# Local-attention layers on eight cores: the four mixes of an item taken in two adjacent pairs over two sets of PSUM banks

## The chip, the cores and the metric

The kernel runs on all 8 cores of one Trainium2 chip. Each core works on 2 of the 16 sequences, with the same program; there is no traffic between cores. The time is that of the slowest core in microseconds, taken on the device; a row of numbers for "the kernel" is the median of several runs. A change of 0.5% is about the least that can be told from none.

## The reference

Two attention blocks come first (causal-mask self-attention, then self- and cross-attention); the change does not touch them. Then six layers follow on x of 16 x 256 x 128, each a windowed attention and a gated feed-forward part:

```python
for i in range(DEPTH):                                   # DEPTH = 6
    x = attn_layer(shift_tokens(x), Wqkv[i], q_scale[i], k_scale[i], Wo[i]) + x
    x = ffn_layer(shift_tokens(x), ln_g[i], ln_b[i], W1[i], b1[i], W2[i], b2[i]) + x

def attn_layer(x, Wqkv, qs, ksc, Wo):                    # 16 heads of 64, windows of 32 tokens
    q, k, v = split(x @ Wqkv)
    q, k = rotate(l2norm(q) * qs), rotate(l2norm(k) * ksc)
    sim = q k^T * 8, each window against itself and the window before, masked
    out = softmax(sim) v
    return out @ Wo
```

`shift_tokens` delays half of the channels by one token.

## The kernel before

A core has 2 sequences and 6 layers, so 12 *items* (`it` = 0 to 11), an item being one layer of one sequence; the even items belong to sequence 0. Each engine has its own program, written out by hand, and the engines meet at semaphores; within an engine the order is the order of the code. Item 0 is written out by itself, items 1 to 11 run in a loop (L1970 on TensorE) in which work of three items is interleaved: the feed-forward part of item `b = it - 1`, the attention of `it`, and the queries and keys of `n = it + 1`.

The rows of item `it` in the order in which TensorE does them. `scores`, `shift` and `turn_probs` for four groups of four heads (a quad) produce softmax probabilities, turned with the keys on the partitions; the turned ones go through the two banks of `p_turn` and ScalarE's `copy_turned` into `prob_t`. When the four are there, four *mixes* follow (`mix(it, v)`, L1856): each multiplies the probabilities of two windows with the inputs of those windows (`xw`; values and output matrix are multiplied into each other once a layer, as `w_vo`). A mix is eight matmuls of 256 columns into the two banks of `p_score`. Each bank is then copied into `y_t` by `copy_mix(it, w)`: ScalarE copies the even w (L1336), VectorE the odd (L1550). Since all four mixes use the same two banks, mix v waits for the copies of mix v-1 (L1859). At the end `attend(it, 0..3)` (L1884) multiplies `y_t` with `w_vo`.

Between the mixes stands work for item n: `turn_windows(n, i)` (L1786) turns the inputs of item n into `p_turn`, from which ScalarE copies them (`copy_windows`, L1313) to `xw`; `project(n, m)` for m = 0 to 7 (L1739 to L1741, six matmuls) makes queries or keys into one of two banks of `p_qk`; `sum_squares(n, m)` (L1783) sums squares over a head. Each projection goes through a chain of engines: ScalarE's `square(n, m)` (L1288), GpSimd's `add_halves(n, m)` (L1164), `sum_squares` on TensorE, ScalarE's `invert_norms` for each two m (logarithm L1298, exponential L1300), and beside it VectorE's `scale(n, m)` (two multiplications, L1510 and L1511), GpSimd's `rotate(n, m)` (L1174), VectorE's `lay(n, m)` (L1521). `project(n, m)` waits for `scale(n, m-2)`, because they share a bank; `scale(n, m)` waits for `square(n, m)`; `rotate(m)` waits for `lay(m-3)`. What `lay` leaves goes by DMA into the pair layout for the scores: keys from SP's queue (L1125), queries from ScalarE's (L1280).

In the even items up to 8 (`prepares`) weights of the next layer are prepared too: `multiply_next_weights(..., 0)` (L229) multiplies value and output matrices into `p_turn`, ScalarE takes the products (`take_next_products`, L236) and later rounds the query and key weights (L199), and GpSimd takes the rest of that rounding (`split_next_weights`, L205). The odd items up to 9 do the second half of the products and the feed-forward weights.

The waits that the change touches: mix v on the copies of mix v-1; `turn_windows(n, 2)` on the copies of the windows; `multiply_next_weights` on the copies of the windows 0 and 1 (`xw_set`), as they leave `p_turn`.

## Time and profile before

| | us |
|---|---|
| median of three runs | 633.09 (630.89, 633.59, 633.09) |
| the profiled execution | 634.36 |
| its span on the slowest core, core 6 | 632.5 |
| spans of the eight cores | 623.5 to 632.5 |

| engine, core 6 | busy us | share of the span |
|---|---|---|
| TensorE matmul (PE) | 584.2 | 92% |
| TensorE weight load (PEld) | 461.1 | 73% |
| VectorE (DVE) | 448.6 | 71% |
| ScalarE (ACT) | 372.4 | 59% |
| GpSimd (POOL) | 329.8 | 52% |

The first 140 us or so belong to the two attention blocks, the layers fill the rest. A row of a timeline gives the start in us, the length, the engine, the line of the kernel, the operation, what it writes and reads, and how many like it were merged (x8); in brackets stands how long the engine was idle before it and who released it. A matmul is pipelined: its length holds its latency, and the next of a row starts after about a third of it. PE and PEld are the same engine's matmuls and weight loads. The profile's time is a single execution of one program; the median of the runs is what the prediction is for.

### The profile page before, as it was taken

The page shows a single profiled execution, that of the slowest core. Times are in us where ns is not written, and L with a number is a line of the kernel's source. Part 1 is how long each engine was busy: PE and PEld are TensorE (multiplying, and loading weights), DVE is VectorE, ACT ScalarE, POOL GpSimd, SP SyncE. Part 2 cuts the span into 40 slices and gives each one's busy share as a digit, 9 for nine tenths or more (in the row PEclk, how much of TensorE's full clock was granted, in tenths as well). Part 3 has the DMA queues.
Part 4 walks back from the last instruction along what each step waited for, and adds up shares of the span by engine and source line. Part 5 has one row for each costly group of instructions (what it writes and reads, how often), then busy time and mean ns, then how long its engine had stood idle before and what let it go on. Part 6 is the DMA issues. An engine that isn't in the chain of part 4 may idle for free. (4 is left out here: it accounts for less than half of the span.)

```text
span 632.5 us, 14625 instructions; the slowest of 8 cores (623.5 to 632.5 us)
## 1 busy us (share of the span) xinstructions
PE 584.2 (92%) x5470; PEld 461.1 (73%) x5470; DVE 448.6 (71%) x904; ACT 372.4 (59%) x730; POOL 329.8 (52%) x314
## 2 busy tenths in 40 slices
PE   8998998978999998979989999899998999999875
PEld 6666675666778787867868788687887878778653
DVE  4577755739895786867869678686786868868622
ACT  3576766636663746637557574666847657475512
POOL 2360000009594772957937777287763977549300
PEclk9799999998899999979999999999999999999997
DMA  8300000015222045130261303513045230402200
GB/s 204 101 3 1 2 2 1 1 36 194 79 67 68 2 114 193 50 85 2 68 238 33 103 1 96 211 42 94 1 117 190 51 86 15 119 3 68 67 1 17
DMA packets 33061, 44.65 MB, mean 71 GB/s; under 512 B 5344, under 2 KB 31968, under 8 KB 32224
## 3 DMA queue, kind: packets, MB, share of 16 engines
q1 hardware_dynamic: 19168, 31.13, 17.4%
q10 hardware_dynamic: 13824, 12.59, 6.0%
q8 instruction: 44, 0.72, 0.5%
q14 instruction: 25, 0.20, 0.1%
HBM read 18.27 MB, written 0.26 MB: 29 GB/s over the span
## 5 line engine op out<-in xcount | busy, mean ns | idle before, releaser
L1164 POOL TENSOR_TENSOR f_sqs<-f_sq 128x256 f32<-128x256 f32 x96 | 78.5, 823 | 150.1 <-ACT f_sq L1288 148.8
L1174 POOL TENSOR_TENSOR f_rot<-f_up,f_vp 128x512 f32<-128x512 f32 x96 | 130.4, 1369 | 19.1 <-DVE f_laid_k L1521 18.7
L1884 PE MATMUL f_plast<-t_y_t,t_w_vo 128*128 128x256 f32 x384 | 90.4, 380 | 0.8 <-ACT t_y_t L1336 0.8
L1181 POOL TENSOR_TENSOR f_prob<-f_prob,f_rden 128x512 f32<-128x512 f32 x48 | 52.5, 1096 | 69.7 <-DVE f_rden L1543 69.7
L1510 DVE TENSOR_TENSOR f_up<-f_pqk,t_straight 128x512 f32<-128x512 f32 x96 | 65.6, 684 | 28.1 <-ACT f_sq L1288 15.3
L1884 PEld LDWEIGHTS f_plast<-t_y_t,t_w_vo 128*128 128x128 f32 x384 | 72.7, 190 | 11.2 <-ACT t_y_t L1336 1.4
L1288 ACT ACTIVATE f_sq<-f_pqk 128x512 f32<-128x512 f32 x96 | 57.1, 596 | 40.0 <-PE f_pqk L1741 36.3
L1739 PE MATMUL f_pqk<-f_xs_hi,t_wqk_hi 128*128 128x256 f32 x192 | 64.4, 336 | 1.1 <-DVE f_vp L1511 1.0
L1511 DVE TENSOR_TENSOR f_vp<-f_pqk,t_crossed 128x512 f32<-128x512 f32 x96 | 65.1, 678 | 0.0
L1783 PE MATMUL f_plast<-f_sqs,t_head_ones 128*128 128x256 f32 x192 | 58.3, 396 | 2.1 <-POOL f_sqs L1164 2.0
L1322 ACT ACTIVATE f_prob<-f_pscore 128x512 f32<-128x512 f32 x48 | 28.8, 599 | 48.0 <-PE f_pscore L1837 47.8
L1866 PE MATMUL f_pscore<-f_prob_t,t_xw 64*128 64x256 f32 x384 | 54.4, 401 | 2.7 <-DVE t_y_t L1550 2.7
L515 ACT ACTIVATE a_prob<-a_ps,a_negmax 128x128 f32<-128x128 f32 (+1 forms) x128 | 47.1, 427 | 16.3 <-DVE a_negmax L669 10.9
L1740 PE MATMUL f_pqk<-f_xs_lo,t_wqk_hi 128*128 128x256 f32 x192 | 54.6, 284 | 0.0
L1521 DVE SCALAR_TENSOR_TENSOR f_laid_k<-f_rn,f_rot 128x512 f32<-128x512 f32 x48 | 42.6, 888 | 16.8 <-ACT f_rn L1300 9.5
L1741 PE MATMUL f_pqk<-f_xs_hi,t_wqk_lo 128*128 128x256 f32 x192 | 54.5, 284 | 0.0
L1828 PE MATMUL f_pscore<-t_k_pairs,t_q_pairs 128*32 128x128 f32 x1536 | 52.1, 279 | 0.0
L1532 DVE TENSOR_REDUCE f_negmax<-f_pscore 128x8 fp32r<-128x512 f32 x48 | 33.1, 689 | 23.8 <-PE f_pscore L1828 23.4
L1866 PEld LDWEIGHTS f_pscore<-f_prob_t,t_xw 64*128 64x128 f32 x384 | 34.0, 186 | 16.1 <-issue 8.0
L1739 PEld LDWEIGHTS f_pqk<-f_xs_hi,t_wqk_hi 128*128 128x128 f32 x192 | 36.5, 190 | 11.7 <-DVE f_vp L1511 7.3
L1828 PEld LDWEIGHTS f_pscore<-t_k_pairs,t_q_pairs 128*32 128x32 f32 x1536 | 43.9, 114 | 0.8
L1538 DVE TENSOR_REDUCE f_den<-f_prob 128x8 f32<-128x512 f32 x48 | 32.5, 678 | 12.7 <-ACT f_prob L1322 12.5
(199 smaller groups left out, 1249.7 us busy)
## 6 DMA issues: line engine op xcount, KB each, us to landing
t_raw<-w_layers SPq DMA_DIRECT2D x6, 2632.0 KB, 11.1
t_k_pairs<-f_laid_k SPq DMA_DIRECT2D x192, 64.0 KB, 2.1
t_q_pairs<-f_laid_q ACTq DMA_DIRECT2D x96, 128.0 KB, 2.2
a_w<-w_attn SPq DMA_DIRECT2D x1, 576.0 KB, 5.1
t_trig<-consts SPq DMA_DIRECT2D x1, 512.0 KB, 6.4
a_x<-x SPq DMA_DIRECT2D x2, 128.0 KB, 3.2
out<-stream SPq DMA_DIRECT2D x1, 256.0 KB, 2.3
a_w<-w_attn SPq DMA_DIRECT2D x1, 196.0 KB, 4.2
```

Of the source, the lines that this page charges most:

```text
L1164: nc.gpsimd.tensor_tensor(out=sqs[:, m % 2], in0=sq[:, m % 2, 0], in1=sq[:, m % 2, 1], op=ALU.add)\
L1174: nc.gpsimd.tensor_tensor(out=rot[:, k % 3], in0=up[:, m % 2], in1=vp[:, m % 2, ::-1, :], op=ALU.add).then_inc(rotated, 1)
L1288: nc.scalar.activation(sq[:, m % 2].rearrange("p a n -> p (a n)"), p_qk[:, m % 2, :], ACT.Square)\
L1510: nc.vector.tensor_tensor(out=up[:, m % 2], in0=src, in1=straight[:, slot, t], op=ALU.mult)
L1511: nc.vector.tensor_tensor(out=vp[:, m % 2], in0=src, in1=crossed[:, slot, t], op=ALU.mult).then_inc(scaled, 1)
L1739: nc.tensor.matmul(out, hi, xs_hi[:], start=True, stop=False)
L1740: nc.tensor.matmul(out, hi, xs_lo[:], start=False, stop=False)
L1741: last = nc.tensor.matmul(out, lo, xs_hi[:], start=False, stop=True)
L1783: nc.tensor.matmul(p_norm[:, t * T:(t + 1) * T], head_ones[:], sqs[:, m % 2, :], start=True, stop=True)\
L1828: last = nc.tensor.matmul(p_score[32 * c:32 * c + 32, j % 2, to].rearrange("p (h k) -> p h k", h=2), q_pairs[:, j, pair, at:at + WINDOW], ...
L1866: last = nc.tensor.matmul(out.rearrange("p (j a n) -> p j a n", j=QUADS, a=2), xw[keys, it % 2, w if odd else w + 2, :], prob_t[keys, :, 2 ...
L1884: last = nc.tensor.matmul(p_att, w_vo[:, layer_of(it) % 2, head, :], y_t[:, head, :], start=(head == 0), stop=(head == HEADS - 1))
```

## The change

`mix_bank(v, odd)` is new: mixes 0 and 2 stay in the two banks of `p_score`, mixes 1 and 3 go into the two banks of `p_turn`. So mix v now waits for the copies of mix v-2. Because `p_turn` also takes the turned windows and the products of the weights, these now wait for copies of the mixes (`mixes_copied`; `mixed_a` and `mixed_v` count ScalarE's and VectorE's copies), and mixes 1 and 3 wait where needed for the copies of turned windows (`windows_turned`). The orders move: on TensorE mix 1 follows mix 0 and mix 3 follows mix 2 directly; the turns of windows 0 to 7 go behind projects 0 and 1; the weights go behind project 5 and its sum of squares. On ScalarE copy 2 goes ahead of squares 0 and 1, copy 6 ahead of square 4. On VectorE copy 3 goes ahead of scales 0 and 1, scale 3 ahead of copy 5, copy 7 ahead of scale 4. In item 0, written out by itself, the orders stay and only the banks and waits change; there too the weights wait for all eight copies. SP's and GpSimd's programs are as before.

```diff
--- before.py
+++ after.py
@@ -1091,8 +1091,12 @@
         LAST = SEQS - 1
         last_tiles = slice(2 * LAST, 2 * LAST + 2)
 
+        def mix_bank(v, odd):
+
+            return p_turn[:, odd, :] if v % 2 else p_score[:, odd, :]
+
         def mix_from(w):
-            return p_score[:, w % 2, :].rearrange("p (w h n) -> p h w n", w=2, n=WINDOW)
+            return mix_bank(w // 2, w % 2).rearrange("p (w h n) -> p h w n", w=2, n=WINDOW)
 
         def mix_to(w):
             odd, at = w % 2, WINDOW * (w - w % 2)
@@ -1451,23 +1455,20 @@
                     round_inputs(n)
                 if attends:
                     copy_mix(it, 0)
+                    copy_mix(it, 2)
                 if makes:
                     square(n, 0)
                     square(n, 1)
                     copy_windows(n, 0)
                     copy_windows(n, 1)
-                if attends:
-                    copy_mix(it, 2)
-                if makes:
                     square(n, 2)
                     invert_norms(n, 0)
                     square(n, 3)
                 if attends:
                     copy_mix(it, 4)
+                    copy_mix(it, 6)
                 if makes:
                     square(n, 4)
-                if attends:
-                    copy_mix(it, 6)
                 if prepares(it):
                     take_next_products(layer_of(it) + 1, 0)
                 if makes:
@@ -1694,22 +1695,21 @@
                     split_inputs(n)
                 if attends:
                     copy_mix(it, 1)
+                    copy_mix(it, 3)
                 if makes:
                     scale(n, 0)
                     scale(n, 1)
-                if attends:
-                    copy_mix(it, 3)
-                if makes:
                     scale(n, 2)
                     lay(n, 0)
+                    scale(n, 3)
                 if attends:
                     copy_mix(it, 5)
                 if makes:
-                    scale(n, 3)
                     lay(n, 1)
+                if attends:
+                    copy_mix(it, 7)
+                if makes:
                     scale(n, 4)
-                if attends:
-                    copy_mix(it, 7)
                 if makes:
                     scale(n, 5)
                     lay(n, 2)
@@ -1783,11 +1783,14 @@
                 nc.tensor.matmul(p_norm[:, t * T:(t + 1) * T], head_ones[:], sqs[:, m % 2, :], start=True, stop=True)\
                     .then_inc(summed, 1)
 
-            def turn_windows(n, i):
+            def turn_windows(n, i, mixes_copied=0):
 
 
                 if i == 0:
                     pe.wait_ge(shifted_in, n + 1)
+                if mixes_copied:
+                    pe.wait_ge(mixed_a, PAIRS_OF_WINDOWS * (n - 1) + mixes_copied)
+                    pe.wait_ge(mixed_v, PAIRS_OF_WINDOWS * (n - 1) + mixes_copied)
                 if i == 2:
                     pe.wait_ge(xw_set, 3 * n + 1)
                 for m in range(4 * i, min(4 * i + 4, WINDOWS + 2)):
@@ -1853,16 +1856,18 @@
                                                ident[:])
                 last.then_inc(turned, 1)
 
-            def mix(it, v):
-
-                if v:
-                    pe.wait_ge(mixed_a, PAIRS_OF_WINDOWS * it + v)
-                    pe.wait_ge(mixed_v, PAIRS_OF_WINDOWS * it + v)
+            def mix(it, v, windows_turned=0):
+
+                if v >= 2:
+                    pe.wait_ge(mixed_a, PAIRS_OF_WINDOWS * it + v - 1)
+                    pe.wait_ge(mixed_v, PAIRS_OF_WINDOWS * it + v - 1)
+                if v % 2 and it + 1 < ITEMS and windows_turned:
+                    pe.wait_ge(xw_set, 3 * (it + 1) + windows_turned)
                 for w in (2 * v, 2 * v + 1):
                     for odd in range(2):
                         keys = slice(64 * odd, 64 * odd + 64)
                         at = WINDOW * (w % 4)
-                        out = p_score[:, odd, 8 * WINDOW * (w % 2):8 * WINDOW * (w % 2 + 1)]
+                        out = mix_bank(v, odd)[:, 8 * WINDOW * (w % 2):8 * WINDOW * (w % 2 + 1)]
                         last = nc.tensor.matmul(out.rearrange("p (j a n) -> p j a n", j=QUADS, a=2),
                                                 xw[keys, it % 2, w if odd else w + 2, :],
                                                 prob_t[keys, :, 2 * (w // 4):2 * (w // 4) + 2, at:at + WINDOW],
@@ -1947,17 +1952,17 @@
             mix(0, 0)
             project(1, 4)
             project(1, 5)
-            mix(0, 1)
+            mix(0, 1, windows_turned=1)
             sum_squares(1, 3)
             project(1, 6)
-            pe.wait_ge(turned_out, 4)
-            turn_windows(1, 1)
+            turn_windows(1, 1, mixes_copied=2)
             mix(0, 2)
             project(1, 7)
             sum_squares(1, 4)
-            mix(0, 3)
+            mix(0, 3, windows_turned=2)
             sum_squares(1, 5)
-            pe.wait_ge(xw_set, 3 + 2)
+            pe.wait_ge(mixed_a, PAIRS_OF_WINDOWS)
+            pe.wait_ge(mixed_v, PAIRS_OF_WINDOWS)
             multiply_next_weights(1, 0)
             attend(0, 0)
             sum_squares(1, 6)
@@ -2018,31 +2023,28 @@
                     pe.wait_ge(exped, QUADS * (it + 1))
                     pe.wait_ge(turned_out, QUADS * (it + 1))
                     mix(it, 0)
+                    mix(it, 1)
                 if makes:
-                    turn_windows(n, 0)
-                    turn_windows(n, 1)
                     project(n, 0)
                     project(n, 1)
-                if attends:
-                    mix(it, 1)
-                if makes:
+                    turn_windows(n, 0, mixes_copied=2)
+                    turn_windows(n, 1, mixes_copied=2)
                     sum_squares(n, 0)
                     project(n, 2)
                     sum_squares(n, 1)
                     project(n, 3)
                 if attends:
                     mix(it, 2)
+                    mix(it, 3, windows_turned=2)
                 if makes:
                     project(n, 4)
                     sum_squares(n, 2)
-                if attends:
-                    mix(it, 3)
-                if prepares(it):
-                    pe.wait_ge(xw_set, 3 * n + 2)
-                    multiply_next_weights(layer_of(it + SEQS), 0)
-                if makes:
                     project(n, 5)
                     sum_squares(n, 3)
+                if prepares(it):
+                    pe.wait_ge(mixed_a, PAIRS_OF_WINDOWS * (it + 1))
+                    pe.wait_ge(mixed_v, PAIRS_OF_WINDOWS * (it + 1))
+                    multiply_next_weights(layer_of(it + SEQS), 0)
                 if attends:
                     attend(it, 0)
                 if makes:
@@ -2053,7 +2055,7 @@
                 if makes:
                     if prepares(it):
                         pe.wait_ge(vo_set, 4 * layer_of(it + SEQS) + 2)
-                    turn_windows(n, 2)
+                    turn_windows(n, 2, mixes_copied=4)
                     project(n, 7)
                     sum_squares(n, 5)
                 if attends:
```

## Rows read from the trace of the kernel before

**Rows 1.** Span and mean granted clock by core, before.

```profile
core 1: 627.8 us, clock 0.975
...
core 6: 632.5 us, clock 0.970
```

**Rows 2.** PE's waits, core 6: releaser, total us, times, longest.

```profile
PE f_pscore L1866 <- DVE t_y_t L1550: 2.7, 3, 0.9
```

**Rows 3.** Timeline, item 3: start, length, engine, line, [idle before <- releaser].

```profile
297.57 1.30 ACT L1288 ACTIVATE f_sq<-f_pqk 128x512 f32<-128x512 f32 x2 [0.80 <-PE f_pqk L1741]
...
298.26 0.69 DVE L1510 TENSOR_TENSOR f_up<-f_pqk,t_straight 128x512 f32<-128x512 f32 x1 [1.17 <-issue]
...
301.71 1.13 PE L1866 MATMUL f_pscore<-f_prob_t,t_xw 64*128 64x256 f32 x8
...
302.78 0.19 PEld L1739 LDWEIGHTS f_pqk<-f_xs_hi,t_wqk_hi 128*128 128x128 f32 x1 [0.33 <-DVE f_vp L1511]
...
303.33 0.68 DVE L1550 COPY t_y_t<-f_pscore 128x512 f32<-128x512 f32 x1
...
303.93 0.67 DVE L1510 TENSOR_TENSOR f_up<-f_pqk,t_straight 128x512 f32<-128x512 f32 x1
...
305.26 0.19 PEld L1739 LDWEIGHTS f_pqk<-f_xs_hi,t_wqk_hi 128*128 128x128 f32 x1 [0.37 <-DVE f_vp L1511]
...
306.50 1.89 PE L1884 MATMUL f_plast<-t_y_t,t_w_vo 128*128 128x256 f32 x8
...
307.74 0.69 DVE L1510 TENSOR_TENSOR f_up<-f_pqk,t_straight 128x512 f32<-128x512 f32 x1
...
310.26 1.60 POOL L1174 TENSOR_TENSOR f_rot<-f_up,f_vp 128x512 f32<-128x512 f32 x1 [0.69 <-DVE f_laid_k L1521]
...
316.87 0.40 PE L1820 MATMUL f_pscore<-t_mask,t_ident_b 128*32 128x256 bf16 x6
```

**Rows 4.** Timeline, item 4, which also multiplies next layer's weights.

```profile
339.04 1.13 PE L1866 MATMUL f_pscore<-f_prob_t,t_xw 64*128 64x256 f32 x8
...
341.48 1.13 PE L1866 MATMUL f_pscore<-f_prob_t,t_xw 64*128 64x256 f32 x8
...
342.42 1.09 PE L229 MATMUL f_pturn<-t_raw 64*128 64x128 f32 x16
...
343.55 1.07 ACT L236 COPY t_w_vo<-f_pturn 128x512 f32<-128x512 f32 x2 [0.34 <-PE f_pturn L229]
...
344.69 1.67 PE L1884 MATMUL f_plast<-t_y_t,t_w_vo 128*128 128x256 f32 x7
...
345.15 0.69 DVE L1510 TENSOR_TENSOR f_up<-f_pqk,t_straight 128x512 f32<-128x512 f32 x1 [0.23 <-ACT f_sq L1288]
...
351.04 0.69 DVE L1510 TENSOR_TENSOR f_up<-f_pqk,t_straight 128x512 f32<-128x512 f32 x1 [1.80 <-ACT f_sq L1288]
...
355.05 0.40 PE L1820 MATMUL f_pscore<-t_mask,t_ident_b 128*32 128x256 bf16 x8
```

**Rows 5.** Timeline, item 11, the last.

```profile
600.65 1.14 PE L1866 MATMUL f_pscore<-f_prob_t,t_xw 64*128 64x256 f32 x8
...
606.73 1.13 PE L1866 MATMUL f_pscore<-f_prob_t,t_xw 64*128 64x256 f32 x8 [0.88 <-DVE t_y_t L1550]
...
608.50 6.77 PEld L1884 LDWEIGHTS f_plast<-t_y_t,t_w_vo 128*128 128x128 f32 x32 [1.04 <-ACT t_y_t L1336]
```

**Rows 6.** Timeline, item 0, written out by hand.

```profile
186.75 0.59 ACT L1336 COPY t_y_t<-f_pscore 128x512 f32<-128x512 f32 x1 [2.12 <-issue]
...
187.39 1.99 PE L1884 MATMUL f_plast<-t_y_t,t_w_vo 128*128 128x256 f32 x8 [0.17 <-ACT t_y_t L1336]
```

**Rows 7.** Timeline, end of item 2 on core 6.

```profile
273.58 0.69 DVE L1521 SCALAR_TENSOR_TENSOR f_laid_k<-f_rn,f_rot 128x512 f32<-128x512 f32 x1 [2.70 <-DMA t_q_pairs<-f_laid_q]
...
273.89 5.35 POOL L205 TENSOR_TENSOR t_wqk_lo<-t_raw,t_wqk_hi 128x1024 fp32r<-128x1024 f32 x2 [1.89 <-ACT t_wqk_hi L199]
...
274.19 2.84 DVE L1521 SCALAR_TENSOR_TENSOR f_laid_q<-f_rn,f_rot 128x512 f32<-128x512 f32 x1
```

2 lines of the change are left out of this document (1 added, 1 removed).

## The prediction

> **What bounds the kernel now.** Times are us of core 6, the slowest, unless said otherwise. I read the cores first [rows 1], then TensorE's waits, then the timelines of an item with and one without weight work, of the last item and of the first. The high busy share of matmuls on the page hides two regimes. In the twelve items the mixes start with the same spacing everywhere, so one item of each kind stands for its kind: item 3 for the six without weight work (1, 3, 5, 7, 9, 10), item 4 for the four with it (2, 4, 6, 8). From `attend(0)` to the next item's scores TensorE runs without a gap: 306.50 to 316.87 is 10.37, 344.69 to 355.05 is 10.36, though item 4 came to this point 0.86 later after its mixes began [rows 3, 4]. What delays `attend(0)` there is delayed in full behind it. Ahead of it, from the first mix on, TensorE stops again and again, and the releaser named is VectorE's `scale` (L1511), not a bank copy: 0.33 ahead of project 4, 0.37 ahead of project 5 [rows 3]. The whole list of waits charges the mixes with 2.7 us in three waits [rows 2], and they are the three of item 11, where nothing stands between the mixes [rows 5].
>
> So the change can take a visible wait away in one item only. In ten others it reorders a stage that VectorE paces: project m waits for scale m-2, scale m for square m, square m for project m.
>
> **The change part by part.** It adds and removes no matmul, copy or DMA. Every copy keeps its size. A mix occupies TensorE 0.94 (341.48 to 342.42) [rows 4]; a copy costs ScalarE 0.59 [rows 6] and VectorE 0.68 [rows 3], where the next VectorE operation starts 0.60 later (303.33 to 303.93).
>
> *Mix 1 with mix 0, and the turns behind projects 0 and 1.* Before, eight turns of 128 columns stand between mix 0 and project 0, and mix 1 behind project 1; they swap places. Project 0 cannot start sooner, since it waits for `split_inputs`. Both blocks hold eight matmuls, so I put the swap at nothing, with its cover in the wait for the layer's output. ScalarE's copy 2 now precedes square 0: 0.59 goes into the 0.80 that it waited for project 0. VectorE's copy 3 goes into the 1.17 that it waited for square 0 [rows 3]. If these covers were gone, 0.6 each would fall on squares and scales, in all ten items. Nor is anything gained: VectorE loses the copy ahead of scale 2, but scale 2 waits for square 2, square 2 for project 2, project 2 for scale 0, and none of these moved. The turns now wait for copies 2 and 3; copy 3 ends at 298.26 - 1.17 + 0.68 = 297.77, while project 1 still runs (square 1 is the second half of the 1.30 from 297.57). The copies of the turns follow square 1 as before, in front of square 2, and mix 3, over 3 us later, is the first to need them.
>
> *Mix 3 with mix 2.* Project 4, behind both mixes, now starts at 301.71 + 1.88 = 303.59 instead of 302.78: 0.8 late, square 4 with it. VectorE meanwhile takes scale 3 in the place of copy 5, 0.60 sooner (303.33 for 303.93), so project 5 is released at 304.65 instead of 305.26. TensorE needs 303.59 plus project 4 and a sum of squares, about 1.2, hence 304.8, and `attend(0)` gains 0.5. That is the upper bound in items without weights. It doesn't last: copies 5 and 7 now both stand ahead of scale 4. From 303.33 to 307.74 VectorE ran seven operations of 0.60, 4.2 of 4.41; scale 5 thus starts 0.2 sooner at best. GpSimd's `rotate(5)` waited 0.69 for `lay(2)`, which follows scale 5 [rows 3], and the last sums of squares wait for GpSimd's halves behind it. So the gain ends between 0.5 and a loss of 0.1, if the 0.8 by which square 4 is late reaches GpSimd; more is excluded, since its 0.69 of waiting ahead of `rotate(5)` takes most of that up. I take 0.25, next to VectorE's 0.2, because two engines must both be early. Six items: 1.5, bounds -0.6 and 3.0.
>
> *Weights behind project 5, after all eight copies.* Before, they followed mix 3 at 342.42 and delayed `attend(0)` by about 1.03. Now project 5 and its sum of squares run first (into the wait), then TensorE waits for VectorE's copy 7. Item 4 runs 37.33 behind item 3 (339.04 against 301.71). Copy 7 is the fourth operation behind scale 3's first: 303.33 + 4 x 0.60 = 305.73, or 343.06, ending at 343.74. Weights from 343.85, `attend(0)` at 344.88 instead of 344.69: 0.2 lost [rows 4]. Queued behind the wait are the weights, `attend(0)`, project 6. ScalarE's product copies come 1.13 behind the weights' start (342.42 to 343.55), so at 344.98; square 5 is behind them in its queue, and scale 5, 1.60 behind the product copies as before (343.55 to 345.15), slips to 346.58, by 1.4. VectorE has 1.80 of waiting further on, ahead of scale 7 at 351.04 [rows 4], which covers it; rotations 5 and 6 also slip, by about 1, and reach the last sum of squares just in time. The key-pair DMAs of SP's queue that follow `lay(2)` and `lay(3)` go out 1.4 later, with scores 1 still some 6 us away. I take 0.2 per item, bounds 0.1 and 0.8 (GpSimd's delay uncovered). Four items: 0.8, bounds 0.4 and 3.2.
>
> *Item 11.* Three steps of mix, copy, mix take 606.73 - 600.65 = 6.08, or 2.03 each, and 1.77 follow to `attend(0)` [rows 5]. Now mix 1 follows mix 0 at 0.94, mix 2 waits for the first copies (2.03), mix 3 for the second (0.94 + 2.03 = 2.97), and `attend(0)` starts at 2.97 + 1.77 = 4.74 instead of 7.85. It gains 3.1. Nothing else is due there, so the bounds are 2.9 and 3.2.
>
> *Item 0.* Its mixes already have other work between them. But the weights now wait for ScalarE's copy 6, which ends at 186.75 + 0.59 = 187.34, the moment from which `attend(0)` now starts [rows 6]; the copy is late because ScalarE issues query DMAs ahead of it. The weights' 1.03 moves behind it: 1.0 lost, bounds 0.8 and 1.1.
>
> Sum: -3.1 + 1.0 - 1.5 + 0.8 = -2.8; with every term at its better or its worse end -5.0 and +2.0. The profiled execution took 634.36 for a span of 632.5; the median of the runs is 633.09. 633.09 - 2.8 = **630.3**, from 628.1 to 635.1.
>
> **A disturbance to reckon with.** On core 6 item 2 ended badly: `lay(6)` waited 2.70 for a query DMA, GpSimd's weight split began in front of `lay(7)`, and `lay(7)` took 2.84, `lay(6)` ahead of it 0.69 [rows 7]. Core 1, on which this did not happen, ends at 627.8, 4.7 earlier [rows 1]; I take that for its price. The Trainium skill, "SBUF — State Buffer", section "SBUF: two separate sides", has the rule: VectorE with two SBUF inputs and GpSimd share a port pair, whoever starts first holds it for its whole instruction, and the other blocks. The rows agree: `lay(7)` began 0.30 behind the split and took four times its length. By that rule the step that this change makes later is a danger, not a constant.
>
> **Rivals.**
> 1. *The gaps in the loop were the bank's after all.* The four mixes share two banks, the same gaps recur in all ten items, and with four banks TensorE keeps its 0.5: 6 x 0.5 = 3.0, nothing lost in the four: 633.1 - 3.1 + 1.0 - 3.0 = 628.0. For it: the upper bound above. Against: the releaser of the gaps is L1511. The Trainium skill, "Perfetto Trace Analysis", section "Optimization Strategy", says that the same gap recurring on the engine that should be saturated can mean too little PSUM for the next tile; here the rows name another engine.
> 2. *The disturbance of item 2 goes away.* Slightly shifted lays may miss the split on every core; the slowest is then one like core 1: 633.1 - 4.7 - 2.8 = 625.6. For it: its lays need to start only 0.30 sooner. Against: the query DMA that was late is not touched.
> 3. *Slower: one more lay meets the split.* In weight items scale 5 is 1.4 late. Past 1.80 the cover is used up, the last lays move against the split, which follows ScalarE and not VectorE, and the slowest core pays the 4.7 once more: 633.1 - 2.8 + 4.7 = 635.0.
> 4. *The pairs do nothing in the loop.* No wait for a copy was there to remove: nothing gained in the six, 3.2 lost in the four: 633.1 - 3.1 + 1.0 + 3.2 = 634.2. For it: [rows 2] name no mix inside the loop. Against: scale 3 does move up.
>
> **How the numbers follow.** Forecast 0.48, rivals 0.17, 0.12, 0.13, 0.10 in that order. 0.5% (3.2 us) is about what a measurement of this kernel can tell from no change. The forecast lies just inside it; a third of its chance (0.16) falls below 629.9. Faster by over 0.5%: 0.16 + 0.17 + 0.12 = 0.45. Slower: 0.13. Within: 0.32 + 0.10 = 0.42. The two sides of the sign are uneven, so one range serves: 626.0 to 635.2 reaches into rivals 2 and 3 and leaves out about one in ten, since the disturbance is the least known term; the forecast's own is 628.1 to 635.1.
>
> **What would show it.** Right: in the last item mixes at 0, 0.94, about 2.0 and 3.0, `attend(0)` at about 4.8, and no mix charged with 0.9 for a copy. In items without weights project 4 some 0.8 later, project 5 some 0.5 sooner against mix 0, and the next scores 0.1 to 0.4 sooner. In weight items a wait of TensorE for L1550 ahead of L229, square 5 some 1.4 later, the next scores 0.2 later. In item 0 `attend(0)` about 1 later. Wrong: a gain in the loop over 0.5 per item, scales 0 or 1 starting later against mix 0, or a lay of over 2 us in another item than the second.

## The result, and the profile after

The changed kernel is slower: 644.05 us (median of 640.63, 644.37, 643.73 and 649.24) against 633.34 us of the kernel before, run beside it; ratio 1.0161, 95% interval 1.0121 to 1.0201. The prediction was 630.3, and 644.05 lies outside its range of 626.0 to 635.2. The profiled execution took 640.63. Its slowest and its fastest core, read as in [rows 1]:

```profile
core 6: 638.8 us, clock 0.967
...
core 7: 624.6 us, clock 0.986
```

The cores have spread: 14.2 us lie between them, where it was 9.0 in the kernel before (623.5 to 632.5). The time from the first `shift` of an item to that of the next shows where. This table is worked out from the timelines, in us; column 11 is what is left of the span. The last two kernels are experiments below.

```
item                    0     1     2     3     4     5     6     7     8     9    10    11
before, core 6        33.67 38.63 41.72 40.94 38.18 38.80 38.53 38.64 38.18 38.64 37.86 44.15
after, core 6         34.77 40.67 39.34 39.08 44.56 41.35 38.52 39.18 38.52 39.15 38.14 41.07
after, core 7         34.71 40.68 39.11 39.37 38.44 38.70 38.52 39.16 38.53 39.15 37.89 40.24
before_later, core 6  33.67 38.63 38.18 38.63 38.17 38.78 38.08 38.64 38.16 38.66 37.34 43.40
fetch_later, core 6   34.76 40.66 38.53 39.18 38.98 38.72 38.53 39.16 38.59 39.18 37.89 40.25
```

Of the 6.3 us between the two spans on core 6, items 4 and 5 alone cost 8.9, items 2 and 3 give back 4.2, items 0 and 1 cost 3.1, the last gives 3.1; every other item loses 0.3 to 0.5 or nothing.

The last item does what [rows 5] let expect. Timeline, item 11, core 6:

```profile
610.03 1.13 PE L1871 MATMUL f_pscore<-f_prob_t,t_xw 64*128 64x256 f32 x8
...
611.00 1.03 PE L1871 MATMUL f_pturn<-f_prob_t,t_xw 64*128 64x256 f32 x8
...
612.08 1.14 PE L1871 MATMUL f_pscore<-f_prob_t,t_xw 64*128 64x256 f32 x8
...
613.02 1.06 PE L1871 MATMUL f_pturn<-f_prob_t,t_xw 64*128 64x256 f32 x8
...
614.72 1.56 PE L1889 MATMUL f_plast<-t_y_t,t_w_vo 128*128 128x256 f32 x6 [0.64 <-ACT t_y_t L1340]
```

The mixes start at 0, 0.97, 2.05 and 2.99, and `attend(0)` at 4.69 instead of 7.85; no mix waits 0.9 for a copy any more [rows 2]. TensorE's waits of the same core show what came in their place (total, times, longest):

```profile
PE f_pqk L1986 <- DVE f_xs L1655: 6.4, 3, 5.0
...
PE f_plast L1783 <- POOL f_sqs L1168: 5.1, 7, 1.1
```

The first is one wait of 5.0 in item 4, and answers to [rows 7], where lay 7 alone met the split. Timeline, end of item 4, core 6 (L1522 is `lay`, L205 GpSimd's split, L1986 TensorE's mean, which needs what VectorE does behind its lays):

```profile
355.67 5.11 POOL L205 TENSOR_TENSOR t_wqk_lo<-t_raw,t_wqk_hi 128x1024 fp32r<-128x1024 f32 x2 [1.72 <-ACT t_wqk_hi L199]
...
356.05 2.53 DVE L1522 SCALAR_TENSOR_TENSOR f_laid_k<-f_rn,f_rot 128x512 f32<-128x512 f32 x1 [3.22 <-DMA t_q_pairs<-f_laid_q]
...
358.50 2.82 DVE L1522 SCALAR_TENSOR_TENSOR f_laid_q<-f_rn,f_rot 128x512 f32<-128x512 f32 x1
...
362.24 1.19 PE L1986 MATMUL f_pqk<-f_xs,t_mean_w 128*128 128x256 f32 x2 [5.00 <-DVE f_xs L1655]
```

Now both lays meet it, in an item where none met it before. In the kernel before, the same core's lay 6 of item 4 waited for its norms and for no transfer, and lay 7, 0.61 behind it, was done ahead of the split:

```profile
354.78 0.69 DVE L1521 SCALAR_TENSOR_TENSOR f_laid_k<-f_rn,f_rot 128x512 f32<-128x512 f32 x1 [1.24 <-ACT f_rn L1300]
```

On cores 0, 1, 4, 5 and 6 of the changed kernel item 4 takes 41.9 to 44.6, on the other three 38.4 to 38.5. Item 2 is no better than before: its lay 7 meets the split on three cores in either kernel (2, 5 and 6 before; 3, 4 and 5 after).

The second wait recurs in the items without weight work: 0.75 in items 1, 3, 7, 9 and 10, 0.29 in item 5 (its longest, 1.1, lies ahead of item 0). Timeline, item 3, core 6, from mix 2 on, as in [rows 3]:

```profile
299.96 1.13 PE L1871 MATMUL f_pscore<-f_prob_t,t_xw 64*128 64x256 f32 x8
...
301.89 0.39 PE L1739 MATMUL f_pqk<-f_xs_hi,t_wqk_hi 128*128 128x256 f32 x1
...
302.95 0.47 PE L1739 MATMUL f_pqk<-f_xs_hi,t_wqk_hi 128*128 128x256 f32 x1
...
304.29 1.89 PE L1889 MATMUL f_plast<-t_y_t,t_w_vo 128*128 128x256 f32 x8
...
308.60 1.60 POOL L1178 TENSOR_TENSOR f_rot<-f_up,f_vp 128x512 f32<-128x512 f32 x1 [0.70 <-DVE f_laid_k L1522]
...
311.84 0.83 DVE L1522 SCALAR_TENSOR_TENSOR f_laid_k<-f_rn,f_rot 128x512 f32<-128x512 f32 x1
...
312.08 1.18 POOL L1168 TENSOR_TENSOR f_sqs<-f_sq 128x256 f32<-128x256 f32 x1
...
313.31 0.70 PE L1783 MATMUL f_plast<-f_sqs,t_head_ones 128*128 128x256 f32 x2 [0.75 <-POOL f_sqs L1168]
...
315.66 0.40 PE L1823 MATMUL f_pscore<-t_mask,t_ident_b 128*32 128x256 bf16 x8
```

Against mix 2, project 4 is at 1.93 (before 1.07), project 5 at 2.99 (3.55), `attend(0)` at 4.33 (4.79), `rotate(5)` at 8.64 (8.55), the scores at 15.70 (15.16). Project 4 is late, as forecast; from project 5 on TensorE is half a microsecond early, and at the scores half a microsecond late. In between lay 4 starts 0.24 ahead of `add_halves(7)` (in short, halves 7), which then takes 1.18, and TensorE stands 0.75 for it. In the kernel before it was the other way round (here from the experiment before_later, item 9, core 6):

```profile
538.16 0.73 POOL L1164 TENSOR_TENSOR f_sqs<-f_sq 128x256 f32<-128x256 f32 x1
...
538.51 0.93 DVE L1521 SCALAR_TENSOR_TENSOR f_laid_k<-f_rn,f_rot 128x512 f32<-128x512 f32 x1
...
538.63 1.03 PE L1783 MATMUL f_plast<-f_sqs,t_head_ones 128*128 128x256 f32 x4
```

There halves 7 came first, took 0.73, and was done at 538.89. Of the four matmuls in the row of sums the last two need it; taken singly, they start at 539.06, 0.17 behind it. The Trainium skill's page "SBUF — State Buffer", section "SBUF: two separate sides", on which the prediction drew for the weight split, agrees at this second place: the engine that began first ran about its own length (halves 0.73, lay 0.83), the other was stretched (lay 0.93, halves 1.18).

### The profile page after: what moved, and what is told of

Same layout as the page of the kernel before. It is cut to its first block and busy times, and to the rows that moved or that the text cites. A ratio compares the mean times of both kernels' runs of the same rounds, so it can differ in the third digit from the quotient of the medians.

```text
span 638.8 us, 14644 instructions; the slowest of 8 cores (624.6 to 638.8 us)
## 1 busy us (share of the span) xinstructions
PE 583.9 (91%) x5470; PEld 461.9 (72%) x5470; DVE 453.9 (71%) x904; ACT 373.0 (58%) x730; POOL 332.5 (52%) x314
## 5 line engine op out<-in xcount | busy, mean ns | idle before, releaser
L1168 POOL TENSOR_TENSOR f_sqs<-f_sq 128x256 f32<-128x256 f32 x96 | 80.0, 837 | 154.0 <-ACT f_sq L1292 152.5
L1178 POOL TENSOR_TENSOR f_rot<-f_up,f_vp 128x512 f32<-128x512 f32 x96 | 131.5, 1375 | 16.1 <-DVE f_laid_k L1522 15.2
L1783 PE MATMUL f_plast<-f_sqs,t_head_ones 128*128 128x256 f32 x192 | 60.0, 399 | 5.9 <-POOL f_sqs L1168 5.1
L1522 DVE SCALAR_TENSOR_TENSOR f_laid_k<-f_rn,f_rot 128x512 f32<-128x512 f32 x48 | 44.6, 929 | 21.9 <-ACT f_rn L1304 9.4
L1533 DVE TENSOR_REDUCE f_negmax<-f_pscore 128x8 fp32r<-128x512 f32 x48 | 33.1, 690 | 22.6 <-PE f_pscore L1831 22.2
L1302 ACT ACTIVATE f_rn<-f_plast 128x512 f32<-128x512 f32 x48 | 28.6, 596 | 23.7 <-PE f_plast L1783 23.6
L1333 ACT COPY f_prob_t<-f_pturn 128x512 f32<-128x512 f32 x48 | 27.5, 589 | 22.4 <-PE f_pturn L1855 22.1
```

The source lines that it names most:

```text
L1168: nc.gpsimd.tensor_tensor(out=sqs[:, m % 2], in0=sq[:, m % 2, 0], in1=sq[:, m % 2, 1], op=ALU.add)\
L1178: nc.gpsimd.tensor_tensor(out=rot[:, k % 3], in0=up[:, m % 2], in1=vp[:, m % 2, ::-1, :], op=ALU.add).then_inc(rotated, 1)
L1783: nc.tensor.matmul(p_norm[:, t * T:(t + 1) * T], head_ones[:], sqs[:, m % 2, :], start=True, stop=True)\
```

## The experiments

Spacings are those of the table; positions are counted from the first mix of the item. Ratios are to the kernel before, run beside each.

**lay4_behind**, the changed kernel with one line ahead of lays 4 to 7:

```diff
+                    dve.wait_ge(halves_sum, PROJ * (n + 1))
```

> The changed kernel with one wait added: VectorE's lay(n, 4) waits until GpSimd has finished add_halves(n, 7). Theory A (lay 4 and halves 7 meet): in the changed kernel lay 4 begins 0.23 ahead of halves 7 in an item without weight work, halves 7 takes 1.17 where it took 0.73 in the kernel before, and TensorE stands 0.74 ahead of the last sums of squares. With the wait halves 7 takes 0.73 again, that wait falls to 0.3 or less, attend 3 and the next scores come 0.4 to 0.6 sooner in items 3, 5, 7, 9 and 10, so the spacing there falls from 39.16 to about 38.6; over five or six items the kernel gains 2 to 3 us, unless disturbances in items 2 and 4 move. Theory B (the items are late for what TensorE itself does: later project 4, four turns moved): halves 7 may be 0.73, but the scores stay at 22.9 behind the first mix and the spacing at 39.16.

Measured 640.39 us, 1.0071 (1.0036 to 1.0106). Timeline, item 9, core 7:

```profile
545.59 0.72 POOL L1168 TENSOR_TENSOR f_sqs<-f_sq 128x256 f32<-128x256 f32 x1
...
546.34 0.69 DVE L1522 SCALAR_TENSOR_TENSOR f_laid_k<-f_rn,f_rot 128x512 f32<-128x512 f32 x1 [0.90 <-POOL f_sqs L1168]
...
546.36 0.70 PE L1784 MATMUL f_plast<-f_sqs,t_head_ones 128*128 128x256 f32 x2 [0.28 <-POOL f_sqs L1168]
```

Halves 7 takes 0.72 again, the wait is 0.28, the scores come at 22.45 instead of 22.90: that is theory A, and 0.45 of the 0.52 that the item lost. But in the kernel before the scores came at 22.38, so nothing is left either of the 0.5 that TensorE gained by `attend(0)`: halves 7 starts at 19.32 with and without this line (19.23 in the kernel before), however early TensorE is. Items 7 and 9 take 38.8 instead of 39.2. Only cores 4 and 6 (of eight) had the long lays of item 4 here, against five in the changed kernel, while six had a long lay 7 in item 2, against three; so the ratio holds more than this line, and the reading rests on the positions in item 9.

**halves7_early**, the changed kernel with GpSimd's order turned in items without weights, and the split behind lay 7 (by itself: after_split, below):

```diff
-                    rotate(n, 6)
+                    if prepares(it):
+                        rotate(n, 6)
                     add_halves(n, 7)
+                    if not prepares(it):
+                        rotate(n, 6)
                     rotate(n, 7)
...
+                    pool.wait_ge(laid, PROJ * (n + 1))
```

> The changed kernel with GpSimd's split behind lay 7 (as in after_split), and in items without weight work GpSimd does add_halves(n, 7) ahead of rotate(n, 6) instead of behind it. Theory A (in these items GpSimd's row of halves and rotations, which shares its turns with VectorE's lays, ends last and eats what the pair of mixes 2 and 3 gains): square 7 is done at about 17.9 behind the first mix, so halves 7 comes at about 18.1 instead of 19.3, TensorE no longer stands ahead of the last sums of squares, attend 3 starts near 20.1 and the next scores near 21.9 instead of 22.9, and the spacing of items 3, 5, 7, 9 and 10 falls from 39.16 to about 38.2, below the 38.63 of the kernel before: 4 to 6 us less than after_split. Theory B (the 0.5 are lost on TensorE itself): the wait ahead of the sums goes, but the spacing stays within 0.2 of 38.6 or above.

Measured 631.47 us, 0.9935 (0.9906 to 0.9964), where after_split has 0.9958 (0.9932 to 0.9984): 1.5 us less, not 4 to 6, and with intervals that overlap. Timeline, item 9, core 7:

```profile
538.55 1.03 PE L1787 MATMUL f_plast<-f_sqs,t_head_ones 128*128 128x256 f32 x4
...
540.96 1.28 DVE L1526 SCALAR_TENSOR_TENSOR f_laid_k<-f_rn,f_rot 128x512 f32<-128x512 f32 x1 [0.40 <-ACT f_rn L1308]
...
541.23 0.40 PE L1827 MATMUL f_pscore<-t_mask,t_ident_b 128*32 128x256 bf16 x8
...
543.76 0.67 PE L1990 MATMUL f_pqk<-f_xs,t_mean_w 128*128 128x256 f32 x2 [0.16 <-DVE f_xs L1659]
```

The wait is gone and the scores start at 21.92, as theory A had it, but the spacing falls to 38.6 only, which is theory B's figure; theory A had 38.2. What TensorE has gained it now loses behind the scores: VectorE still has lays 6 and 7 to do, lay 6 takes 1.28 beside the rotation, and the mean and the maxima come behind them, so that the mean now waits 0.16 for VectorE. Taking the first wait away gives 0.5 of the 1.0 at the scores; that the next limit is VectorE's row behind the lays is read from these rows and was not tested by a run of its own.

**products_late**, the changed kernel with ScalarE's copies of the weight products behind square 5:

```diff
-                if prepares(it):
-                    take_next_products(layer_of(it) + 1, 0)
                 if makes:
                     square(n, 5)
                     invert_norms(n, 1)
+                if prepares(it):
+                    take_next_products(layer_of(it) + 1, 0)
+                if makes:
                     pair_queries(n, 0)
```

> The changed kernel with ScalarE's copies of the weight products moved behind square 5 and invert_norms(n, 1), in the four items 2, 4, 6, 8. Theory A (the late square 5 is what makes the query and key transfers late, so that lay 6 waits for a query transfer and meets the weight split): square 5 starts near 11.3 behind the first mix instead of 14.2, the key transfers of the second quad go out 1.4 sooner, lay 6 of item 4 no longer waits 3 us for a transfer, and items 4 and 5 together fall from 83 to 86 to about 77.7 on the cores on which they were long: 4 to 8 us gained in all. Undisturbed weight items also fall from 38.5 to 38.2 or less. Theory B (the transfer is late for something that does not hang on square 5, such as another transfer in the same place): square 5 is early, undisturbed items gain 0.3 or less, but lay 6 of item 2 or 4 still waits over 2 us on some cores and the kernel stays within 2 us of the changed one.

Measured 643.20 us, 1.0116 (1.0061 to 1.0170). Square 5 came early (11.29 in item 8 of core 7, where the changed kernel has 14.18), but undisturbed items 6 and 8 stayed at 38.52, and in item 4 lay 6 waited 2.1 to 2.6 for the query transfer on every core, on cores 2 and 7 long enough for lay 7 to meet the split. Timeline, item 4, core 7:

```profile
360.24 0.69 DVE L1523 SCALAR_TENSOR_TENSOR f_laid_k<-f_rn,f_rot 128x512 f32<-128x512 f32 x1 [2.50 <-DMA t_q_pairs<-f_laid_q]
...
360.85 2.84 DVE L1523 SCALAR_TENSOR_TENSOR f_laid_q<-f_rn,f_rot 128x512 f32<-128x512 f32 x1
```

Theory A falls and theory B stands: the late square 5 is not what makes the transfer late.

**after_split**, the changed kernel with GpSimd's split of the next weights behind lay 7:

```diff
                 if prepares(it):
+                    pool.wait_ge(laid, PROJ * (n + 1))
                     for half in range(2):
```

> The changed kernel with one wait added: GpSimd's split of the next weights begins when lay(n, 7) is done. Theory A (the loss in items 4 and 5 is that lays 6 and 7 meet the split): no lay of an item with weight work takes over 1.3 us; what stays on a core with a late query transfer is that wait alone, at most 1 us on TensorE; items 4 and 5 fall from 83 to 86 together to about 78 to 79 and the kernel gains 4 to 8 us, to 636 to 640. Theory B (the late transfer is the cost by itself and the long lays only fill the time, or GpSimd, which went from the split into the next normalise without a pause, passes the delay on): TensorE waits as long as before, or its wait moves to the turned probabilities, and under 2 us is gained.

Measured 633.39 us, 0.9958 (0.9932 to 0.9984), 10.7 less than the changed kernel. Timeline, item 4, core 5, which had the late transfer:

```profile
353.86 0.69 DVE L1523 SCALAR_TENSOR_TENSOR f_laid_k<-f_rn,f_rot 128x512 f32<-128x512 f32 x1 [2.96 <-DMA t_q_pairs<-f_laid_q]
...
354.47 0.68 DVE L1523 SCALAR_TENSOR_TENSOR f_laid_q<-f_rn,f_rot 128x512 f32<-128x512 f32 x1
...
355.23 4.69 POOL L205 TENSOR_TENSOR t_wqk_lo<-t_raw,t_wqk_hi 128x1024 fp32r<-128x1024 f32 x2 [3.21 <-DVE f_laid_q L1523]
...
356.07 0.67 PE L1987 MATMUL f_pqk<-f_xs,t_mean_w 128*128 128x256 f32 x2 [1.01 <-DVE f_xs L1656]
```

The transfer is as late as before, but TensorE waits 1.01 instead of 5.00, and the item takes 40.3 instead of 41.9 to 44.6. So the meeting of lays and split is the larger part of the price.

**fetch_later** and **fetch_earlier** ask why the transfer is late. DMA view of the changed kernel, core 0, from 20.9 to 22.9 us behind the first mix of item 4. Each queue has its packets, MB and share of 16 DMA engines; then come the query transfers issued there, the last number being their median us from issue to landing. Queue q10 carries those transfers, q8 and q14 carry instructions.

```profile
q10 hardware_dynamic: 279, 0.25, 38.3%
q8 instruction: 1, 0.02, 4.0%
q14 instruction: 1, 0.01, 1.6%
...
t_q_pairs<-f_laid_q ACTq DMA_DIRECT2D x2, 128.0 KB, 3.4
```

and the same stretch of item 8, where lay 6 is on time:

```profile
q10 hardware_dynamic: 288, 0.26, 39.0%
...
t_q_pairs<-f_laid_q ACTq DMA_DIRECT2D x2, 128.0 KB, 2.1
```

Two transfers land in either stretch, 288 packets, 18 on each of 16 engines. In item 4, 9 are missing, one engine's share of one transfer; they follow singly from 23.5 on. The 3.4 is a median of two: the transfer that lay 6 waits for, issued at 20.95, lands 3.9 later; its like in item 8 takes 2.1. The packet of q8 starts at 22.2 and holds an engine for 1.28 us (4.0% of 16 x 2.0), to 23.5. Of such packets there are 44 in the execution, one every 14 us or so. In the changed kernel and in the kernel before, on all eight cores, one starts between 20.7 and 23.1 in items 2 and 4, and none between 17 and 24 in items 6 and 8.

What the change moves is the transfer. In item 4 the q8 packet starts at about 22.2 to 22.7 on nearly every core of both kernels (23.1 on core 6 after), but the query transfer is issued at 20.6 in the kernel before, where it mostly has its packets through by then, and at 20.95 in the changed one. Lay 6 of item 4 is 0.35 late at most on any core before, and 1.3 to 2.1 late on five cores after. The Trainium skill, "Runtime: NRT & Kernel Launch", section "Instruction fetch mechanics", says that an engine's program is streamed in blocks of 256 instructions by a DMA queue of its own while it runs, and that crossing a block is mostly hidden. The count agrees with q8 being TensorE's, which has 2 x 5,470 matmuls and weight loads here (44 x 256 = 11,264). No wait of TensorE is put down to it, but in the query transfer it is not hidden. The two experiments change nothing in the changed kernel but the matmuls at the very start, whose results nothing uses, and with their number the place of everything behind them in TensorE's program:

```diff
-WARM = 20
+WARM = 5
...
-                nc.tensor.matmul(p_out[:, 0, 0:P], ones, ones, start=True, stop=True)
+                nc.tensor.matmul(p_out[:, 0, 0:4 * P].rearrange("p (c n) -> p c n", n=P), ones,
+                                 ones.unsqueeze(1).broadcast_to([P, 4, P]), start=True, stop=True)
```

(fetch_earlier: 35 of 64 columns.)

> The changed kernel with only the matmuls at its very start (which compute nothing) made fewer and longer: 5 of 512 columns for 20 of 128, so that TensorE's program is some 60 instructions shorter ahead of the layers. In items 2 and 4 a packet of the instruction queue lands at 21 to 23 us behind the first mix, in the same microsecond as the query transfer that lay 6 waits for; in items 6 and 8 it lands at 25. Theory A (that packet delays the query transfer, and lay 6 with it): the packets move about 3 us later, lay 6 comes at about 23.3 in items 2 and 4 as in 6 and 8, no lay takes over 1.3 us on any core, items 4 and 5 take about 38.5 and 38.7 everywhere, and the kernel comes to about 636. Theory B (the transfer is late for another reason that belongs to items 2 and 4): lay 6 waits 2 us or more for it there as before, and the kernel stays within 3 us of 644.

Measured 630.26 us, 0.9928 (0.9894 to 0.9962): 14 us less than the changed kernel, by an edit that lies before all layers. The packets of items 2 and 4 came at 23.4 and at 25.4 or later; lay 6 started at 23.3 to 23.4 in items 2, 4, 6 and 8 on every core, and items 2 and 4 take 38.5 to 39.0. In item 4, core 0, the two lines of the same stretch read as those of item 8 above (288 packets, landing 2.1). That is theory A.

> The changed kernel with the matmuls at its very start made more and shorter: 35 of 64 columns for 20 of 128, some 60 instructions more ahead of the layers, so that packets of the instruction queue come about 3 us earlier in every item. Theory A (such a packet delays the query transfer it meets): in items 2 and 4 the packets come at 18 to 20 and lay 6 is on time there; in items 6 and 8 they move from 25 to about 22, and lay 6 is now late there, by 1 us or more, on some cores with lays of over 2 us, where no run so far has shown one. Theory B: items 2 and 4 stay late, items 6 and 8 stay on time.

Measured 645.84 us, but that is not the reading: its start matmuls took 15.2 us instead of 7.5, and the layers began 10 us later. In the layers, item 2 (packet at 16.5) is on time on all cores, 38.5. In item 4 the packet came at 21.0 to 21.2 on four cores, and there lay 6 was 0.7 to 1.6 late, on core 5 with a lay 7 of 2.84; on two others, with only a packet of q14 in the transfer, it was 0.3 and 0.6 late. In items 6 and 8 the expectation failed: packets at 22.3 to 22.9 and at 24.7 to 25.7, and lay 6 on time everywhere. So it is not enough that a packet lands in the neighbourhood: what fits is that it must start while the query transfer still has packets for its engine.

The traces of all fourteen kernels, items 2, 4, 6 and 8 on eight cores each, say where that is. In the eight whose loop has the changed order, a q8 packet starts between 21.0 and 22.3 in 62 of 256 cases, and lay 6 is late in all 62, by 0.4 to 2.5 us. With the packet from 22.3 to 23.1 it is late, by about 2, in 4 of 30 (core 6 in item 4 of the changed kernel, 23.1, is one; what delays these four is open). With none from 17.5 to 23.3 it is more than 0.3 late in one of 164. In the six with the order of before, lay 6 is late by 0.5 to 1.5 in all 24 cases with a packet from 20.7 to 21.4, and by 0.4 at most in the other 168. The Trainium skill, "DMA: Bandwidth & Descriptors", section "Queues, rings and completion order", has each DMA engine take turns between the queues and finish a whole packet before it changes; the single straggling engine of item 4 agrees with that.

**before_later**, the kernel before with the start of fetch_later.

> The kernel before with only the matmuls at its start changed as in fetch_later (5 of 512 columns for 20 of 128), so that the packets of TensorE's instruction queue come about 3 us later. This gives the change a partner without the meeting: fetch_later against before_later is what the change does by itself. Theory A (both kernels lose to the same packets, the changed one more): lay 6 in items 2 and 4 comes at 22.95 behind the first mix as in items 6 and 8, item 2 takes about 38.2 on every core, and the kernel gains 2 to 5 us; the change by itself then costs 1 to 4 us, from 0.53 in each item without weight work, 0.35 in each with it, 1.0 in item 0, less 3.1 in the last. Theory B (the start edit gains by itself, whatever the packets do): item 2 stays as it was, and the first item starts sooner by what the kernel gains.

Measured 630.30 us, 0.9945 (0.9917 to 0.9972). Item 2, core 6:

```profile
271.93 0.69 DVE L1521 SCALAR_TENSOR_TENSOR f_laid_k<-f_rn,f_rot 128x512 f32<-128x512 f32 x1 [1.24 <-ACT f_rn L1300]
```

Lay 6 waits for its norms and no transfer, and items 2 and 3 take 38.2 and 38.6 on all cores. The layers begin no sooner (159 to 164 us with both starts), so this is theory A. With the packets out of the way in both kernels, the changed one stands at 0.9928 and the other at 0.9945, with intervals that overlap: no difference is shown. On core 6 of the table the change costs 7.2 in items 0 to 10 and gives 3.15 back in the last; but on five other cores of before_later the granted clock falls in the last item, which takes them 46.4 to 47.6, so that the slowest cores of the two end alike (628.1 and 628.4).

**last_only**, the kernel before with the pairs in item 11 alone:

```diff
+        def mix_bank(it, v, odd):
+            return p_turn[:, odd, :] if it == ITEMS - 1 and v % 2 else p_score[:, odd, :]
...
+                behind = 2 if it == ITEMS - 1 else 1
+                if v >= behind:
```

> The kernel before with the pairing in item 11 alone: mixes 1 and 3 of the last item go into the other two banks and wait for the copies of mix v-2; items 0 to 10 as before. Theory A (the last item gains what the waits of its mixes held, as the prediction had it): mixes at about 0, 0.94, 2.0 and 3.0, attend 0 at about 4.7 instead of 7.85, 3.1 us less in all, about 630. Theory B (the copies, not the banks, set the pace: eight copies on two engines): attend 0 comes at 6 or later and under 1.5 us is gained.

Measured 631.01 us, 0.9934 (0.9894 to 0.9974). Item 11, core 6, whose first mix is at 590.94:

```profile
595.62 1.56 PE L1888 MATMUL f_plast<-t_y_t,t_w_vo 128*128 128x256 f32 x6 [0.64 <-ACT t_y_t L1339]
```

`attend(0)` comes at 4.68, as theory A had it.

**later_item0**, fetch_later with item 0 as before:

```diff
-            pe.wait_ge(mixed_a, PAIRS_OF_WINDOWS)
-            pe.wait_ge(mixed_v, PAIRS_OF_WINDOWS)
+            pe.wait_ge(xw_set, 3 + 2)
             multiply_next_weights(1, 0)
```

> fetch_later with item 0 as in the kernel before: its four mixes in two banks, its weights behind mix 3 without a wait for the copies; the loop as changed. Theory A (the wait for ScalarE's copy 6 ahead of the weights costs the 1.0 in item 0, and what follows from it lowers TensorE's granted clock in item 1): item 0 falls from 34.7 to 35.9 to about 33.7 to 34.2, item 1 takes 39.16 on all cores instead of 40.67 on half of them, 1 to 2.5 us in all. Theory B (the fall of the clock in item 1 has nothing to do with item 0's order): 40.7 stays on some cores, and about 1.0 is gained.

Measured 628.50 us, 0.9927 (0.9901 to 0.9954); fetch_later has 0.9928, so the ratios do not show the gain of 1 to 2.5 us. The spacings do: item 0 takes 33.6 to 34.0 on seven cores and item 1 there 39.2; on core 5 item 0 took 34.85 and item 1 40.67. So theory A's first half, item 0, holds on seven cores; what lengthens item 0 on the eighth is open, and in before_later core 4 had a long item 0 (34.64) with nothing behind it. Its second half, that item 0's order brings the long item 1, is not shown: fetch_later has a long item 1 on four cores, not on all, and last_only, whose item 0 is as before, has one on two (40.11).

**first_pair**, later_item0 with mixes 2 and 3, their copies and the weights as before in items 1 to 10:

```diff
-            return it > 0 and v % 2 == 1
+            return it > 0 and v == 1 or it == ITEMS - 1 and v == 3
```

> later_item0 with the second pair undone in items 1 to 10: mixes 2 and 3 share two banks again, with their copies, the weights and scale 3 where they stood before; mix 1 still follows mix 0, the turns stand behind project 1, and item 11 has both pairs. Theory A (the first pair is free, and all that the loop loses comes with the second): items without weights take 38.63 and items with weights 38.17, as in the kernel before, so 0.53 and 0.35 less than in later_item0, some 4 to 5 us in all. Theory B (the turns that were moved, or copies 2 and 3 ahead of the first squares and scales, cost something too): spacings between those of the two kernels.

Measured 627.20 us, 0.9908 (0.9874 to 0.9941). Items 3, 7 and 9 take 38.6 to 38.8, items 2, 6 and 8 mostly 38.1 to 38.2: theory A. In these items the first pair is free, and the loss of 0.35 to 0.53 belongs to the second. The time fell by 1.3 us and not by 4 to 5, with intervals that overlap: in the profiled execution seven cores now end at 617.3 to 624.8 (620.0 to 626.4 in later_item0), but core 5, with long items 0, 1 and 5, ends at 627.6. Item 10 grew to 37.8 to 38.9, from 37.3 to 37.9 in the kernel before: q8 packets now start at 19.9 to 21.0 there, and on all cores lay 6 waits for its query transfer, 2.59 on core 6.

**last_split** and **last_split_later**, the kernel before with the pairs in item 11 and the split behind lay 7, without and with the start of fetch_later.

> The kernel before with the pairing in item 11 alone (as last_only) and with GpSimd's weight split behind lay 7. Theory A (the slow cores of the kernel before lose their 4 to 5 us in item 2 to the meeting of lay 7 with the split): no lay over 1.3 us, item 2 takes 39 to 40 on every core, item 3 38.6, and the kernel gains 3.1 from the last item and about 3 to 5 from item 2: 624 to 627. Theory B (GpSimd is late for its next work when the split waits): the normalisations of the next item come later, and under 1 us is gained over last_only.

> The kernel before with the pairing in item 11 alone, GpSimd's weight split behind lay 7, and the start edit of fetch_later. Theory A (split and packets are one disturbance, so the second cure adds little to the first): within 2 us of last_split, at 625 to 627. Theory B (they add up): 623 or less.

Measured 627.01 us, 0.9885 (0.9836 to 0.9935), and 625.05 us, 0.9862 (0.9828 to 0.9895). Item 2 takes 38.6 to 39.3 with the split alone and 38.2 to 38.4 with both. The two times lie 2 us apart, as theory A had it: one disturbance, of which the split's wait takes away most. Both experiments are faster than the kernel before and than the changed one.

## Why the prediction was wrong

**The last item** was right: mixes, `attend(0)` and 3.1 us on core 6. On other cores it gave more: the kernel before has three cores where the granted clock falls to 0.5 (1.2 of 2.4 GHz) before the last item's mixes are done, with what is left of the span 46.3 to 46.5 long instead of 43.1 to 44.4; after, all cores have 40.2 to 41.3.

**The first pair** was right where the query transfer stayed undisturbed: nothing gained, nothing lost (items 2, 3 and 6 to 9 of first_pair).

**The six items without weights** were wrong, and here is the first step that failed: "So the gain ends between 0.5 and a loss of 0.1 ... since its 0.69 of waiting ahead of `rotate(5)` takes most of that up". The moves of projects 4 and 5 and `attend(0)` were as forecast; then each item lost 0.53 instead of gaining 0.25 (item 5 nothing). The prediction named GpSimd's last halves, but judged them by one wait in front of a rotation and did not read when they end. Halves 7 ended only 0.17 ahead of its sum already before, so hardly any gain of TensorE could pass it; and VectorE, which the change made early, now started lay 4 ahead of halves 7 and stretched it. The first costs the forecast gain, the second is 0.45 of the loss (lay4_behind). Item 5, where TensorE's wait for halves 7 is 0.29 instead of 0.75, agrees. Instead of -1.5 the term is about 5 x 0.53 = +2.6.

**The weight items** were right in mechanism and taken too small. Timeline, item 8, core 7 (first mix at 481.09):

```profile
493.12 1.16 PE L229 MATMUL f_pturn<-t_raw 64*128 64x128 f32 x16 [0.35 <-issue]
...
495.93 0.69 DVE L1511 TENSOR_TENSOR f_up<-f_pqk,t_straight 128x512 f32<-128x512 f32 x1 [1.72 <-ACT f_sq L1292]
...
500.66 0.69 DVE L1511 TENSOR_TENSOR f_up<-f_pqk,t_straight 128x512 f32<-128x512 f32 x1 [0.98 <-ACT f_sq L1292]
```

TensorE's weights start at 12.03, 0.1 behind the end of VectorE's copy 7 (11.93), though the row names no releaser; square 5 comes at 14.18 instead of 12.67. Scale 5 waits 1.72 for it, and the 1.80 ahead of scale 7 [rows 4] is down to 0.98: the cover held. Undisturbed, each of the four items costs 0.35 (0.44 in item 6) instead of 0.2, 1.5 for 0.8.

**Item 0** cost the 1.0 that was forecast (1.1 on core 6), and by its mechanism [rows 6]:

```profile
186.66 0.59 ACT L1340 COPY t_y_t<-f_pturn 128x512 f32<-128x512 f32 x1 [2.13 <-issue]
...
187.29 1.16 PE L229 MATMUL f_pturn<-t_raw 64*128 64x128 f32 x16 [1.28 <-ACT t_y_t L1340]
...
188.39 1.99 PE L1889 MATMUL f_plast<-t_y_t,t_w_vo 128*128 128x256 f32 x8
```

What was not foreseen is item 1, 40.7 to 40.8 instead of 39.2 on seven of eight cores. Busy time by stretch (stretch, length, busy us of the five engines, granted clock, DMA share, GB/s), core 6, where item 1 was long, then core 3, where it was not:

```profile
208.00:210.00 2.00, 1.32 (x11) 0.92 (x9) 1.10 (x4) 1.99 (x4) 2.00 (x3) 1.00 0.00 0
210.00:212.00 2.00, 2.00 (x16) 1.91 (x17) 2.00 (x7) 1.07 (x3) 2.00 (x4) 0.90 0.03 8
212.00:214.00 2.00, 2.00 (x7) 1.08 (x6) 0.10 (x2) 1.50 (x2) 1.27 (x2) 0.50 0.00 0
```

```profile
204.00:206.00 2.00, 1.32 (x11) 0.92 (x10) 1.10 (x4) 1.99 (x4) 2.00 (x3) 1.00 0.00 0
...
208.00:210.00 2.00, 2.00 (x16) 1.53 (x16) 1.12 (x4) 1.56 (x3) 1.17 (x2) 1.00 0.00 0
```

The same stall, 1.32 busy of 2.00, stands ahead of both; on core 6 the clock then falls to 1.2 GHz, on core 3 not. A long item 1 stands on seven cores here, on four in fetch_later, on one with item 0 as before (later_item0), but also on two in last_only, whose item 0 was never changed. Why it comes on some cores is open.

**The disturbance** is where most of the time went, and here the second and costlier step failed. It is rival 3, "one more lay meets the split", which had 0.13 and ended at 635.0. Its point of decision was wrong: it was to come when scale 5 had used up VectorE's 1.80, and that was never used up. Nor do the lays move against the split by it: in undisturbed items the split starts 1.17 behind lay 7 in both kernels. The meeting comes when the query transfer ahead of lay 6 is late, and the prediction had put that aside with "the query DMA that was late is not touched", under rival 2. The change leaves the transfer as it is, but issues it 0.35 later, and in item 4 a packet of the instruction queue now falls into it on four cores; on core 6, the fifth with a late transfer, the packet comes behind it. Its price was too low as well: 4.7 was read from one late lay; two long lays and the clock behind them cost items 4 and 5 together 8.9. That the disturbance is most of the excess is shown from both ends: take the meeting away and the changed kernel takes 10.7 us less (after_split), take the late transfer away and it takes 14 less (fetch_later), where 13.75 lie between forecast and measurement. That fetch_later ends at 630.26, the forecast's number, is luck: it is not the kernel forecast for, and its items without weights lose where the forecast had a gain.

## What to carry to other kernels

Where engine pairs trade work back and forth, a gain of one engine is worth what the last operation of every other leaves it: look for slack at the end of the stage, not at one wait in its middle. A transfer that is late in some items and never in others should be held against the other queues in the DMA view before it is called a constant. A long operation that may be met by chance is better ordered by a wait than left to timing: the split behind lay 7 costs nothing in the undisturbed items 6 and 8 (38.52 with and without) and saved 10.7 us.

## What was not expected of the hardware

An edit of matmuls that compute nothing, in the first 10 us, moved what happens 250 us later and the time by 14 us (ratio 1.0161 to 0.9928), because it moves the packets by which, as their count and their places say, TensorE's program arrives. Each is 0.02 MB and no wait of TensorE is put down to it; starting while a 128 KB transfer was landing, one took that landing from 2.1 to 3.9 us, by holding one of 16 engines. Moved the other way, the packets left item 2 free, still met item 4 on four cores and harmed neither 6 nor 8: the place is narrow.
